# Output normalisation spread over a group of the scan, eight places for the output weights, and the first rows of a chunk copied into PSUM by ScalarE

### Which function is being tuned?

```python
def step(St, inp):
    q_t, k_t, v_t, a_t, b_t = inp
    err = jnp.einsum('bhvk,bhk->bhv', St, k_t) - v_t
    St = a_t[..., None] * St - (b_t[..., None] * err)[..., None] * k_t[:, :, None, :]
    o_t = jnp.einsum('bhvk,bhk->bhv', St, q_t)
    return (St, o_t)
...
o = _delta_rule(q, k, v, a, beta)          # 4 x 512 x 16 heads x 128
mu = jnp.mean(o, axis=-1, keepdims=True)
var = jnp.mean(jnp.square(o - mu), axis=-1, keepdims=True)
o = (o - mu) * lax.rsqrt(var + 1e-05) * ln_w + ln_b
g = jax.nn.sigmoid(x @ Wg).reshape(b, s, NH, DV)
o = (o * g).reshape(b, s, NH * DV)
return o @ Wo
```

### What was edited?

The four parts of a group's normalisation move from steps 0 to 3 of the next group's first chunk to places over its first three chunks, and not the same ones on each engine. The product with `Wo` for the third window moves to the last window's second group, with eight weight places instead of four, and these loads are issued behind those of the context. ScalarE copies the kept outputs of the next chunk into `ec` at step 4 of each chunk, and VectorE multiplies them by the decays in PSUM. Where ScalarE's copy waits, it waits for the last write to those rows.

```diff
@@ -145,10 +145,13 @@
 NORM_PARTS = 4
-PART_AT = {("step", 0, t): t for t in range(NORM_PARTS)}
+PART_AT = {("step", 0, 0): 0, ("step", 1, 0): 1, ("step", 2, 4): 2, ("step", 2, 6): 3}
+PART_SQUARE_AT, PART_ROOT_AT, PART_TURN_AT = ("step", 0, 5), ("step", 1, 5), ("step", 2, 4)
+PART_MEAN_AT, PART_VAR_AT, PART_SCALED_AT = ("step", 0, 3), ("step", 1, 2), ("node", 2)
 WO_AT = {("step", 1 + h // CH, h % CH): h for h in range(NH)}
...
 WO_PART = 4
+WO_SLOTS = 8
@@ -161,6 +164,8 @@
 NSLOT = 2
+FILL_AT = 4
+QW_CH = lambda qw: qw * CH
 READ_AT = ("step", 3, 0)
@@ -397,6 +402,7 @@
         wos = [view(G, at_group(0, g), [1, HID]) for g in range(NG - 1)] + [view(xnT, 0, [1, HID])]
+        wos += [view(bbc, i * HID, [1, HID]) for i in range(WO_SLOTS - NG)]
         ring = Ring(ring_items())
@@ -544,10 +552,10 @@
-            products = [0] if scan and full(w - 1) else []
+            products = [1] if scan and full(w - 1) else []
             products += ["end"] if not more else []
-            def in_slots(scan_slot, output, wo_head, x1_rows, project, early=False):
+            def in_slots(scan_slot, output, wo_head, x1_rows, project, early=False, parts={}):
@@ -555,8 +563,8 @@
                         scan_slot(G, slot)
-                        if slot in PART_AT and out_before(G) is not None:
-                            output(out_before(G), PART_AT[slot])
+                        if slot in parts and out_before(G) is not None:
+                            output(out_before(G), parts[slot])
                         if g in products and slot in WO_AT:
@@ -646,10 +654,10 @@
                         context_loads()
-                    if not more and G == G0 and slot in WO_AT and WO_AT[slot] + WO_PART < NH:
+                    if not more and G - G0 in products and slot in WO_AT and WO_AT[slot] + WO_SLOTS < NH:
                         h = WO_AT[slot]
                         sp.wait_ge(wo_used, h + 1)
-                        sp.dma_start(wos[h % WO_PART], wo[h + WO_PART]).then_inc(wo_full[h // WO_PART + 1], 16)
+                        sp.dma_start(wos[h % WO_SLOTS], wo[h + WO_SLOTS]).then_inc(wo_full[(h + WO_SLOTS) // WO_PART], 16)
                     if not more and G == NGT - 1 and slot == ("step", 3, 0):
@@ -658,11 +666,7 @@
-                    sp.wait_ge(og_ready, NG - 1)
                     sp.wait_ge(ag_full, heads_by(w))
-                    for hh in range(WO_PART):
-                        sp.dma_start(wos[hh], wo[hh]).then_inc(wo_full[0], 16)
-
                     sp.wait_ge(work_full, ring.at[("UT", G0 - 1, NCK - 1)] + 1)
@@ -673,6 +677,12 @@
                     sp.dma_start(sh.WQ, w6[W_QUERY]).then_inc(wq_loaded, 16)
+
+                    sp.wait_ge(og_ready, NG - 1)
+                    sp.wait_ge(heads_ready, heads_by(w))
+                    sp.wait_ge(values_ready, heads_by(w))
+                    for hh in range(WO_SLOTS):
+                        sp.dma_start(wos[hh], wo[hh]).then_inc(wo_full[hh // WO_PART], 16)
@@ -956,7 +966,7 @@
                         pe.wait_ge(wo_full[h // WO_PART], 16 * WO_PART)
-                    mm(yacc[:], OG[:, h, :], sh.last_wo[h] if i else wos[h % WO_PART], start=(h == 0), stop=(h == NH - 1)).then_inc(wo_used, 1)
+                    mm(yacc[:], OG[:, h, :], sh.last_wo[h] if i else wos[h % WO_SLOTS], start=(h == 0), stop=(h == NH - 1)).then_inc(wo_used, 1)
@@ -987,7 +997,7 @@
                 if scan:
-                    in_slots(scan_slot, output, wo_head, lambda i: None, project, early=more)
+                    in_slots(scan_slot, output, wo_head, lambda i: None, project, early=more, parts=PART_AT)
                 else:
@@ -1164,7 +1174,26 @@
+                def fill_chunk(N):
+
+                    G, ck = divmod(N, NCK)
+                    qw = groups_width(G)
+                    if ck == 0:
+                        act.wait_ge(work_by["D"], ring.count(("X", G, qw - 1)))
+                    elif G or ck == 3:
+                        act.wait_ge(work_by["D"], ring.count(("M", G, 1) if ck == 3 else ("M32", G, qw - 1)))
+                    else:
+                        act.wait_ge(eo_zero, 1)
+                    if N >= 2:
+                        act.wait_ge(node_ready, N - 1)
+                    if N - 2 >= FIRST_OUT * NCK:
+                        act.wait_ge(o_kept, N - 2 - FIRST_OUT * NCK + 1)
+                    nc.scalar.activation(view(ec, N % 2 * COLS, [QW_CH(qw), NH], [1, QW_CH(qw)]),
+                                         view(EO, G % 2 * EO_ROW + ck * CH * qw, [TS * qw, NH], [1, CH * qw]), ACT.Copy).then_inc(ec_filled, 1)
+
                 def scan_slot(G, slot):
+                    if slot[0] == "step" and slot[2] == FILL_AT and G * NCK + slot[1] + 1 < NGT * NCK:
+                        fill_chunk(G * NCK + slot[1] + 1)
                     if slot == PACK_AT and G + 1 < NGT:
@@ -1179,7 +1208,8 @@
                 if scan:
-                    in_slots(scan_slot, output, lambda i, h: None, lambda i: None, project)
+                    in_slots(scan_slot, output, lambda i, h: None, lambda i: None, project,
+                             parts={PART_SQUARE_AT: 0, PART_TURN_AT: 2})
                 else:
@@ -1346,7 +1376,7 @@
                 if scan:
-                    in_slots(scan_slot, output, lambda i, h: None, lambda i: None, project)
+                    in_slots(scan_slot, output, lambda i, h: None, lambda i: None, project, parts={PART_ROOT_AT: 2})
                 else:
@@ -1459,11 +1489,11 @@
                         dve.wait_ge(values_ready, heads_by(w))
-                    if N - 2 >= FIRST_OUT * NCK:
-
-                        dve.wait_ge(o_kept, N - 2 - FIRST_OUT * NCK + 1)
                     at = N % 2 * COLS
-                    chain.link(tt(by_row(ec, at, QW * CH), by_row(EO, g % 2 * EO_ROW + ck * CH * QW, TS * QW), from_start(ck), ALU.mult))
+                    rows = by_row(ec, at, QW * CH)
+                    if N:
+                        dve.wait_ge(ec_filled, N)
+                    chain.link(tt(rows, rows if N else by_row(EO, 0, TS * QW), from_start(ck), ALU.mult))
                     keys = view(ec, at, [QW * CH, NH], [QW, CH])
@@ -1539,6 +1569,8 @@
                     between(g, ck)
+                    if ("node", ck) == PART_SCALED_AT and out_before(G0 + g) is not None:
+                        output(out_before(G0 + g), 3)
                     if ck == NCK - 1:
@@ -1590,7 +1622,7 @@
                     dve.wait_ge(wo_used, NH * (i + 1))
-                    tile = (w - 1 if products[i] == 0 else w) - (NWIN - NOUT)
+                    tile = (w if products[i] == "end" else w - 1) - (NWIN - NOUT)
                     tt(X1[:, tile, :], X1[:, tile, :], yacc[:], ALU.add).then_inc(x1_taken, 1)
@@ -1608,7 +1640,8 @@
                         if G == 0:
-                            chain.link(nc.vector.memset(view(EO, 0, [1, NH * TS * QW]), 0.0))
+                            nc.vector.memset(view(EO, 0, [1, NH * TS * QW]), 0.0).then_inc(eo_zero, 1)
+                            dve.wait_ge(eo_zero, 1)
                         else:
@@ -1623,7 +1656,7 @@
                 if scan:
-                    in_slots(scan_slot, output, lambda i, h: None, x1_rows, project)
+                    in_slots(scan_slot, output, lambda i, h: None, x1_rows, project, parts={PART_MEAN_AT: 0, PART_VAR_AT: 1})
                 else:
```

More of the change, by code:

```diff
@@ L451, in delta_rule_phase @@
         ec_final = sem("ec_final")
+        ec_filled = sem("ec_filled")
+        eo_zero = sem("eo_zero")
         sq_ready = sem("sq_ready")
```

### Where does the old version spend its time?

How to read it: one execution, slowest core, us unless ns; L and a number is a source line. 1 busy time by engine, 2 the same in 40 slices (tenths; PEclk the granted TensorE clock), 3 DMA queues, 4 the chain that set the end, 5 groups by cost and what they waited for, 6 DMA issues and landing times. The chain is left out here.

```text
span 1224.4 us, 16168 instructions; the slowest of 8 cores (1192.6 to 1224.4 us)
## 1 busy us (share of the span) xinstructions
PE 930.0 (76%) x5340; PEld 801.3 (65%) x5340; DVE 750.1 (61%) x2264; ACT 335.6 (27%) x986; POOL 552.3 (45%) x887
## 2 busy tenths in 40 slices
PE   3873666868869786687796977778788898468898
PEld 2872656867768786576685866665577787336684
DVE  3680968975868786679488797742265564612321
ACT  1451224323234242324142231213113132102210
POOL 0231756655555655656456464633455645300000
PEclk9876778976889797788688895779888697579899
DMA  5855275452665545263344430454212021409000
GB/s 143 241 156 101 76 120 116 117 140 57 173 114 157 109 154 157 62 167 104 122 143 125 142 126 24 99 191 122 57 48 65 20 42 55 157 4 380 21 1 17
DMA packets 51874, 135.51 MB, mean 111 GB/s; under 512 B 12816, under 2 KB 29392, under 8 KB 46032
## 3 DMA queue, kind: packets, MB, share of 16 engines
q1 hardware_dynamic: 50928, 132.91, 39.1%
q10 hardware_dynamic: 864, 1.57, 0.6%
HBM read 127.60 MB, written 7.08 MB: 110 GB/s over the span
## 5 line engine op out<-in xcount | busy, mean ns | idle before, releaser
L753 PE MATMUL qkvb<-xnT,wt 128*128 128x128 f32 (+1 forms) x1088 | 177.3, 324 | 50.4 <-DMA wt<-in_wall 43.7
L753 PEld LDWEIGHTS qkvb<-xnT,wt 128*128 128x128 f32 x1088 | 166.1, 236 | 58.9 <-DMA wt<-in_wall 46.5
L1385 DVE SCALAR_TENSOR_TENSOR z<-ybuf,chan_s,z 128x128 f32<-128x128 f32 x480 | 191.7, 450 | 19.0 <-ACT carry L1024 14.5
L1504 DVE TENSOR_TENSOR tmp<-gs,ec 128x240 f32<-128x240 f32 (+7 forms) x480 | 121.6, 253 | 59.0 <-POOL gs L1268 45.7
L1268 POOL TENSOR_TENSOR gs<-gs,D 128x560 f32<-128x560 f32 (+1 forms) x64 | 120.4, 1881 | 66.9 <-DMA gs<-packed_rows 66.9
L1507 DVE TENSOR_TENSOR ec<-ec,tmp 128x240 f32<-128x240 f32 (+7 forms) x480 | 128.7, 268 | 16.5
L1312 POOL TENSOR_TENSOR mL<-mL,mask 128x128 f32<-128x128 f32 (+2 forms) x71 | 54.9, 780 | 116.8 <-ACT mL L1142 116.5
L1193 POOL TENSOR_TENSOR D<-D,A 128x32 f32<-128x32 f32 (+6 forms) x224 | 99.3, 443 | 15.8
L1202 POOL TENSOR_TENSOR z<-z,sg 128x128 f32<-128x128 f32 x64 | 30.8, 481 | 162.1 <-ACT sg L1039 138.4
L753 PE MATMUL ag<-xnT,wt 128*128 128x128 f32 x672 | 97.0, 296 | 0.0
L753 PEld LDWEIGHTS ag<-xnT,wt 128*128 128x128 f32 x672 | 90.9, 211 | 3.3 <-issue 1.4
(11 more groups left out here) (226 smaller groups left out, 1762.9 us busy)
## 6 DMA issues: line engine op xcount, KB each, us to landing
wt<-in_wall SPq DMA_DIRECT2D x32, 1280.0 KB, 7.1
wt<-in_wall SPq DMA_DIRECT2D x24, 768.0 KB, 7.5
gs<-packed_rows SPq DMA_DIRECT2D x32, 576.0 KB, 5.3
gs<-packed_rows SPq DMA_DIRECT2D x32, 280.0 KB, 6.3
Wgu<-in_wgu SPq DMA_DIRECT2D x2, 2816.0 KB, 23.0
raw_rows<-stage SPq DMA_DIRECT2D x8, 513.0 KB, 5.7
bbc<-beta_rows SPq DMA_DIRECT2D x4, 1024.0 KB, 6.0
EO<-in_wall SPq DMA_DIRECT2D x4, 768.0 KB, 8.5
```

The lines of the kernel that those rows point to most:

```text
L753: last = mm(out, wbufs[h % NBUF][:, k, wgt, :], xnT[:, k, first:], start=(k == 0), stop=(k == KT - 1))
L1385: ins = nc.vector.scalar_tensor_tensor(zj, ybuf[:, s, j, tap:tap + P], chan_s[:, h, j * TAPS + tap:j * TAPS + tap + 1], zj, ALU.mult, ALU.add)
L1504: chain.link(tt(tm, view(gs, N % NSLOT * 2 * ROWS + QW * ROW_AT[t], [QW * ROW(t), NH], [1, wd]), view(ec, e0, [QW * CH, NH], [0, wd]), ALU ...
```

### What were the times without the change?

| | |
|---|---|
| two runs | 1224.61 and 1264.77 us, median 1244.69 us |
| profiled execution's own time | 1226.54 us |
| span of its slowest core (3) | 1224.4 us (the cores: 1192.6 to 1224.4 us) |
| busy: TensorE, VectorE, GpSimd, ScalarE | 930.0 us (76%), 750.1 us (61%), 552.3 us (45%), 335.6 us (27%) |
| 600 to 790 us (third window) | TensorE busy 151.71, VectorE 153.84 of 190 us, granted clock 0.78 |
| 850 to 875 us (in the last window's first group) | TensorE busy 15.06, VectorE 2.19 of 25 us, clock 0.80 |
| 875 to 900 us | TensorE busy 22.15 of 25 us, clock 1.00 |
| 900 to 1000 us (last window) | TensorE busy 89.18, VectorE 55.03 of 100 us, clock 0.81 |

### What was expected?

VectorE and TensorE were taken to bound the last two windows by turns, stopping for each other. Gains of 20, 14 and 7 us sum to 41, less 5 for the clock: from 1224.6 to 1189 us, range 1166 to 1214.

### Faster or slower?

Faster: a run takes 4.2% less time than it did.

The changed kernel takes 1180.82 us (median of 11 runs, 1166.73 to 1192.66) against 1231.82 us for the kernel before (10 runs). The ratio is 0.9584, with a 95% interval of 0.9537 to 0.9632: about 51 us less, where 36 were forecast. The profiled execution's slowest core spans 1181.7 us, from 1224.4; over the eight cores the mean span falls from 1210.9 to 1165.5 us, and the mean granted clock of TensorE rises from 0.829 to 0.844.

The account below looks back on a forecast made before the run.

Parts of the forecast that it names:

- The normalisation: Four parts back to back in the next group's first chunk; spreading them fills VectorE's idle time with steps: 20 us.
- the credit: Under half of about 48 us of VectorE idle time in seven groups inside the scan: 20 us.
- The output weights: Last window's first group, product with Wo: eight places remove TensorE's 12.7 us wait, new order some of 7.4: 14 us.
- The chunk starts: One input in PSUM could save 15 us over 64 chunks, ScalarE's copy hidden; half on the path: 7 us.
- the forecast's way to a slower kernel: ScalarE's copies come late at most chunk starts, eating all three gains: 1232 us; chance of slower than 2%: 0.05.
- The clock: A fuller TensorE may get a lower granted clock (0.81 at 89% busy, 1.00 after a pause): 5 us taken back.

### Why the forecast held, and which terms were mis-sized

The kernel became 51 us faster (ratio 0.9584), mainly because the output normalisation no longer stops the engines. With its four parts put back into the first chunk in six of the seven groups that have one, the scan's last two windows took 29.9 us more (525.4 against 495.5 us), and VectorE again waited 41.6 and 12.0 us ahead of its last and second parts, against 10.5 and 2.7 us with the change. The second cause is the eight places for the output weights, about 17 to 19 us: with four places and all else changed, the group that holds the product took 92.0 us instead of 73.4, and the last two windows 512.8 us instead of 495.5. The two together, 47 to 49 us, come near the 49.6 us by which those windows shrank.

Seen from TensorE the 49.6 us have two parts, averaged over the eight cores. Its idle time there fell by 29.9 us (117.8 to 87.9). Its busy time fell by 19.7 us (427.1 to 407.4) for the same matmuls, because its granted clock rose from 0.820 to 0.859: busy time times clock is 350 us before and after. The forecast counted idle time alone and gave the clock the wrong sign.

- **The normalisation, forecast at 20 us, measured at 30.** The waits were named rightly: the chain mean, squares, variance, root, spread needs four engines in turn, and packed into four steps it leaves little to do between its links. Mis-sized was the credit. The forecast gave back under half of the 48 us that VectorE had waited, because TensorE had used them for work that must still be done. That work was still done, but it took less time: with the parts back in the first chunk in six groups TensorE's idle time in the last two windows was only 12.1 us longer (100.0 against 87.9), and the other 18.2 us of the 30 were busy time of the same matmuls (425.6 against 407.4) at a clock of 0.824 instead of 0.859. One group, the last window's first, gave only 0.7 us; TensorE waits there 3.1 and 6.8 us for the context's loads, but that this is the reason is not shown.
- **The output weights, forecast at 14 us, measured at 17 to 19.** The waits for weights (12.7 us) were named rightly, but not what made the longest. It was 9.5 us for one load. That load stood in SyncE's queue behind eight packing transfers of another purpose for about 5 us after its place was free, and 5.4 us passed from its issue until TensorE went on. With four places and the weight loads issued ahead of those transfers, the group fell from 92.0 to 81.9 us, and the last two windows from 512.8 to 504.0 us; about half of what the missing places cost is that order. The later group and the new order against the context loads brought nothing: with eight places but the product in the first group as before, the two groups took 137.3 us against 139.6, and with four places in the later group 159.9 against 156.6 before the change.
- **The chunk starts, forecast at 7 us, measured at a net 1 us in the last two windows; not settled for the whole kernel.** The operations fell from 669 and 511 ns to 426 and 293, 15 us in all as forecast. That half of this is on the path is not borne out there. With the copy left out, the start operations took 37 us instead of 23, VectorE's 37.3 us of waits for ScalarE's copy were gone, 30.6 us of waits for TensorE came in their place, and those windows took 496.4 against 495.5 us. The net hides a gain in the third window, which took 254.0 us without the copy and 244.5 to 248.5 in five kernels with it, and a loss of about 4 us in the last. The whole kernel without the copy measured 0.963 of the kernel before, where a worth of 7 us would give 0.964, but its runs are too few to say. This also bears on the forecast's way to a slower kernel, that copies late at most chunk starts eat the gains: copies are late at 17 of 63 starts, and the gains stood.
- **The clock, forecast to take back 5 us, gave time instead.** The forecast read a lower clock for a fuller TensorE from one stretch of 100 us at 0.81 and a short one at 1.00, but TensorE was 89% busy in both (89.18 of 100 and 22.15 of 25 us), so the two rows do not show it. The mean granted clock rose from 0.829 to 0.844 over the whole span. In the last window the granted clocks of its four groups on the slowest core went from 0.83, 0.88, 0.83 and 0.72 to 0.87, 0.93, 0.87 and 0.84, averages between TensorE's levels of 1.2 and 2.4 GHz. In the last two windows this is the 19.7 us above; with six groups' normalisation put back TensorE's busy time was 18.2 us longer again.

Against the forecast, the normalisation came out 10 us higher, the output weights 3 to 5 us higher and the chunk starts about 6 us lower, and the 5 us taken back for the clock were not lost; the clock's gain is inside the first two. In all 36 us were forecast, 51 measured. That the time itself came out only 8 us under the forecast of 1189 is in part luck: the forecast started from 1224.6 us, and the kernel before has a median of 1231.82 us over its ten runs.

The Trainium skill, in "SBUF — State Buffer", section "Who interferes with whom", says that a two-input operation of VectorE with both inputs in SBUF contends with GpSimd's reads. The trace agrees: with one input moved to PSUM the same product fell from a mean of 669 to 426 ns, and its longest from 1649 to 433 ns. In the kernel before, 18 of the 32 larger starts ran while no GpSimd instruction did, in a mean of 421 ns, as short as with PSUM; the 14 others took 988 ns in the mean.

The Trainium skill, in "TensorE: Matmul & The Clock Gate", section "What's actually happening", says that the default state is throttled and activity releases the throttle. By that rule fewer gaps bring clock, not cost it. The trace agrees in direction: from before to changed TensorE's idle time in the last two windows fell from 117.8 to 87.9 us and its clock rose from 0.820 to 0.859. The sum of idle time alone does not set the clock, though: with four weight places it was 102.1 us at 0.850, with the normalisation in one chunk 100.0 us at 0.824.

### What carries over to other kernels?

A chain that passes through four engines can cost its latency where its links stand side by side in the engines' orders; set each link several slots behind the one that feeds it, and the last one where its engine waits anyway (here 30 us of 1232). A gain that is worked out from idle time alone can be too low: look at what the granted clock does to the work that stays, as here, where 18 of those 30 us were the same matmuls in less time. Before more buffers are given to a late load, look at the issuing engine's queue: a wait for something else may stand in front of it. An operation made shorter may be worth little where waits for another engine follow it.

### What did the runs show that was not expected?

TensorE's busy time in the last two windows ranged from 407.4 to 427.1 us over eight orders of the same work, and times the granted clock it was 349 to 352 us in each. One weight load that stood behind eight small packing transfers (4.84 us to issue, and the wait ahead of them) cost about 9 us; reordering two blocks of SyncE's slot with no more memory gave this back (the group fell from 92.0 to 81.9 us, the last two windows from 512.8 to 504.0). And 37.3 us of waits for ScalarE's copies, the third largest wait of VectorE in the changed kernel, cost no such time: removed, 30.6 us of waits for TensorE came in their place.
